# A 32-expert layer with shared experts first and token-major last products, and six local attention depths without a hardware loop

**Trace summary.** One profiled execution on the slowest core, in us unless ns is written; L12 is line 12 of the kernel. 1 busy time (PEld: TensorE's weight loads), 2 busy tenths in 40 slices (PEclk: granted clock), 3 DMA queues, 4 the chain that ended last, 5 costly groups with the idle time before them and its releaser, 6 DMA issues. The chain is left out here.

```text
span 1654.7 us, 25053 instructions; the slowest of 8 cores (1605.1 to 1654.7 us)
## 1 busy us (share of the span) xinstructions
PE 1314.3 (79%) x8628; PEld 811.6 (49%) x8628; DVE 867.0 (52%) x1912; ACT 792.3 (48%) x1454; POOL 248.0 (15%) x140
## 2 busy tenths in 40 slices
PE   4796869984979888898889989988945487968864
PEld 1784744442546455373553643734722244635843
DVE  4432434434844673956839538566324595434342
ACT  3212331123857664855748448456423485714342
POOL 1310000000013430703307006033000000001010
PEclk8775768876979898998998778987755698958795
DMA  2000035002000020020200200202016620400000
GB/s 53 11 1 1 1 98 165 1 2 75 2 1 1 1 81 1 0 80 0 80 0 0 80 0 0 80 0 80 0 38 196 190 85 2 157 1 1 1 1 2
DMA packets 42364, 64.79 MB, mean 39 GB/s; under 512 B 7239, under 2 KB 33729, under 8 KB 40849
## 3 DMA queue, kind: packets, MB, share of 16 engines
q1 hardware_dynamic: 41057, 63.36, 12.4%
q10 hardware_dynamic: 1232, 0.50, 0.1%
HBM read 52.78 MB, written 11.08 MB: 39 GB/s over the span
## 5 line engine op out<-in xcount | busy, mean ns | idle before, releaser
L1899 POOL TENSOR_TENSOR cosed<-cosed,sined 128x1024 f32<-128x1024 f32 (+1 forms) x48 | 106.7, 2223 | 408.0 <-DVE sined L1869 408.0
L1471 PE MATMUL ps<-work,prob 128*128 128x128 f32 (+1 forms) x768 | 123.5, 287 | 17.6 <-ACT prob L1509 10.1
L1471 PEld LDWEIGHTS ps<-work,prob 128*128 128x128 f32 (+1 forms) x768 | 97.4, 150 | 59.1 <-ACT prob L1509 36.7
L1739 PE MATMUL ps<-Wqkv,shifted 128*128 128x512 f32 x192 | 111.4, 716 | 18.9 <-PEq L145 18.1
L1810 ACT COPY values<-ps 64x512 f32<-64x512 f32 x192 | 111.4, 580 | 11.4 <-PE ps L1748 9.5
L1748 PE MATMUL ps<-Wqkv,shifted 128*64 128x512 f32 x384 | 111.3, 683 | 3.1 <-ACT values L1810 3.1
L1535 DVE TENSOR_REDUCE top<-ps 128x1 f32<-128x512 f32 (+1 forms) x128 | 72.7, 580 | 62.8 <-PE ps L1462 62.8
L1509 ACT ACTIVATE prob<-ps,top 128x154 f32<-128x154 f32 (+1 forms) x192 | 83.7, 495 | 22.0 <-DVE top L1535 21.5
L1462 PE MATMUL ps<-keys,queries 72*128 72x512 bf16 x128 | 53.2, 426 | 44.7 <-DMA keys<-keys_parts 26.6
L1436 ACT COPY turned<-ps 128x512 f32<-128x512 f32 (+1 forms) x128 | 73.8, 578 | 22.3 <-PE ps L1471 21.8
L1754 PEld LDWEIGHTS ps<-work,cosed 128*128 128x128 f32 x384 | 48.1, 157 | 70.0 <-issue 28.0
(11 more groups left out here) (519 smaller groups left out, 2871.7 us busy)
## 6 DMA issues: line engine op xcount, KB each, us to landing
Wqkv<-in_L_ffn_Wqkv SPq DMA_DIRECT2D x7, 1536.0 KB, 9.1
relative<-rows SPq DMA_DIRECT2D x32, 288.0 KB, 4.9
window<-relative SPq DMA_DIRECT2D x16, 512.0 KB, 6.9
table<-in_c_xpos SPq DMA_DIRECT2D x7, 512.0 KB, 7.2
Wo<-in_L_ffn_Wo SPq DMA_DIRECT2D x6, 512.0 KB, 4.9
gate<-in_L_ffn_gate SPq DMA_DIRECT2D x9, 256.0 KB, 6.7
up<-in_L_ffn_up SPq DMA_DIRECT2D x9, 256.0 KB, 7.2
down<-in_L_ffn_down SPq DMA_DIRECT2D x9, 256.0 KB, 7.7
```

The lines of the kernel that those rows point to most:

```text
L1471: mm = nc.tensor.transpose(turned_at(i)[:, g, k, :], prob[:, i % PR, g, a:a + m], core.const["ident"])
L1739: mm = nc.tensor.matmul(made(kind)[:, BLK * half:BLK * half + BLK], xs[:, WIN + P * t:WIN + P * t + P], Wqkv[:, INNER * kind + BLK * half: ...
L1899: nc.gpsimd.tensor_tensor(cosed[:, s % 4, 0:width], cosed[:, s % 4, 0:width], sined[:, 0:width], ALU.add).then_inc(added, 1)
```

**Timings so far.**

| what | value |
|---|---|
| median time of three runs | 1605.89 us |
| the profiled execution, slowest core (3), its own time and span | 1654.7 us |
| spans of the 8 cores in it | 1605.1 to 1654.7 us |
| mean granted TensorE clock, by core | 0.800 to 0.837 |
| busy: PE, DVE, ACT, POOL | 79%, 52%, 48%, 15% of the span |
| instructions | 25053 |
| queue "instruction" (two): packets, MB | 37 and 38, 0.61 and 0.31 |
| gated<-ps, ACT, 128x512, x36 | 21.5 us busy, mean 597 ns |
| hidden<-ps,gated, DVE, 128x512, x36 | 24.9 us busy, mean 691 ns |

**Reference program.**

```python
def _L0_ffn_ref(x, router_w, router_bias, gate_w, up_w, down_w, sgate_w, sup_w, sdown_w):
    TOPK = 4                                         # of 32 experts
    logits = flat.astype(jnp.float32) @ router_w.T + router_bias
    scores = jax.nn.softmax(logits, axis=-1)
    topk_scores, topk_idx = jax.lax.top_k(scores, TOPK)
    topk_scores = topk_scores / jnp.clip(topk_scores.sum(axis=-1, keepdims=True), 1e-12, None)
    h = jax.nn.silu(jnp.einsum('nd,ehd->neh', flat, gate_w)) * jnp.einsum('nd,ehd->neh', flat, up_w)
    expert_out = jnp.einsum('neh,edh->ned', h, down_w)
    sel = jnp.take_along_axis(expert_out, topk_idx[:, :, None], axis=1)
    out = (sel * topk_scores.astype(flat.dtype)[:, :, None]).sum(axis=1)
    out = out + jax.nn.silu(flat @ sgate_w.T) * (flat @ sup_w.T) @ sdown_w.T

def _L1_ffn_ref(x, Wqkv, q_scale, k_scale, Wo, ln_g, ln_b, W1, b1, W2, b2):
    ...
    for i in range(DEPTH):                           # DEPTH = 6
        x = attn_layer(shift_tokens(x), Wqkv[i], q_scale[i], k_scale[i], Wo[i]) + x
        x = ffn_layer(shift_tokens(x), ln_g[i], ln_b[i], W1[i], b1[i], W2[i], b2[i]) + x
    return x
```

**Change tried.** In the expert layer everything from the logits on stands in one stage. The weights of all experts are fetched at its start, the shared ones first. TensorE runs the logits, then the 4 shared experts, then the 32 routed ones. The routing steps of VectorE stand between its operations for the shared experts. The down product of a routed expert takes the hidden values as stationary operand, in four products of 128 tokens, so tokens lie on partitions; VectorE multiplies each by its token's weight, a column, and adds it to a running total in SBUF. The total is turned back by four products with the identity and added to the shared experts' bank. `top_weights` and `spread_rows` are no longer called here. In the local attention layer a Python loop writes six depths, the last without the fetch of a next depth's weights, and the empty stages before the loop and at the end of each depth are gone.

```diff
--- before.py
+++ after.py
@@ -1201,8 +1201,9 @@
 
 def l0_ffn(core):
 
+
     nc, io = core.nc, core.io
-    E, SH = 32, 4
+    E, SH, TOP = 32, 4, 4
     x = core.xT
     with ExitStack() as mem:
         sb = lambda shape, name="work", dtype=F32: core.buffer(mem, shape, name, dtype)
@@ -1210,79 +1211,132 @@
         router, rbias = core.weights("router", mem, l0_ffn_weights)
         fetch_experts = lambda g: core.fetch(f"experts{g}", [(t[:, g:g + 4, :], io["L0_ffn_" + n][:, g:g + 4, :])
                                                             for t, n in ((gate, "gate"), (up, "up"), (down, "down"))])
-        fetch_experts(0)
+        fetch_experts(E)
         core.need("router")
-        logits, w = sb([P, TILES, E], "logits"), sb([P, TILES, E], "weights")
-        with core.stage("logits_done", "logits_out") as (block, logits_done, logits_out):
-            @block.tensor
-            def _(pe):
-                for t in range(TILES):
-                    mm = nc.tensor.matmul(core.bank(0)[:, E * t:E * t + E], x[:, P * t:P * t + P], router, start=True, stop=True)
-                mm.then_inc(logits_done, 1)
-
-            @block.vector
-            def _(dve):
-                dve.wait_ge(logits_done, 1)
-                nc.vector.tensor_tensor(logits, core.bank(0)[:, 0:E * TILES].rearrange("p (t e) -> p t e", e=E),
-                                        rbias.unsqueeze(1).broadcast_to([P, TILES, E]), ALU.add).then_inc(logits_out, 1)
-        pick = sb([96, E, P], "pick", BF16)
-        top_weights(core, logits, E, 4, True, w, pick)
-        parts = spread_rows(core, mem, w, E)
-
-        U, R = E + SH, E
-        act_out, hidden = sb([P, 2, BLK], "gated"), sb([P, 2, BLK], "hidden")
-        for g in range(4, E + SH, 4):
+        for g in range(0, E, 4):
             fetch_experts(g)
         core.start_ahead()
-        with core.stage("inner_done", "silu_done", "hidden_ready", "down_done", "dve_step") as \
-                (block, inner_done, silu_done, hidden_ready, down_done, dve_step):
+        logits, rest, w = sb([P, TILES, E], "logits"), sb([P, TILES, E], "rest"), sb([P, TILES, E], "weights")
+        m, best = sb([P, TILES], "row"), sb([P, TILES, 8], "best")
+        RING, LAG = 4, 2
+        gated, hidden, total = sb([P, 2, BLK], "gated"), sb([P, RING, BLK], "hidden"), sb([P, TILES, P], "total")
+
+        U = SH + E
+        expert = lambda i: E + i if i < SH else i - SH
+        with core.stage("logits_done", "shifted", "exp_done", "route_step", "inner_done", "silu_done", "hidden_ready", "shared_done", "down_done",
+                        "weighted", "x_added") as \
+                (block, logits_done, shifted, exp_done, route_step, inner_done, silu_done, hidden_ready, shared_done, down_done, weighted, x_added):
             @block.tensor
             def _(pe):
                 def inner(i):
-                    if i % 4 == 0:
-                        pe.wait_ge(*core.fetched[f"experts{i}"])
+                    if expert(i) % 4 == 0:
+                        pe.wait_ge(*core.fetched[f"experts{expert(i)}"])
                     if i >= 2:
                         pe.wait_ge(hidden_ready, i - 1)
-                    nc.tensor.matmul(core.bank(i % 2), gate[:, i, :], x, start=True, stop=True)
-                    mm = nc.tensor.matmul(core.bank(2 + i % 2), up[:, i, :], x, start=True, stop=True)
-                    if i < R:
-                        mm = nc.tensor.matmul(core.bank(4 + i % 2), pick[:, i, :], parts, start=True, stop=True)
-                    mm.then_inc(inner_done, 1)
+                    nc.tensor.matmul(core.bank(i % 2), gate[:, expert(i), :], x, start=True, stop=True)
+                    nc.tensor.matmul(core.bank(2 + i % 2), up[:, expert(i), :], x, start=True, stop=True).then_inc(inner_done, 1)
 
                 def outer(i):
                     pe.wait_ge(hidden_ready, i + 1)
-                    nc.tensor.matmul(core.bank(6), down[:, i, :], hidden[:, i % 2, :], start=(i == 0),
-                                     stop=(i == U - 1)).then_inc(down_done, 1)
-
+                    if i < SH:
+                        nc.tensor.matmul(core.bank(6), down[:, expert(i), :], hidden[:, i % RING, :], start=(i == 0), stop=(i == SH - 1)).then_inc(shared_done, 1)
+                        return
+                    r = i - SH
+                    if r >= 2:
+                        pe.wait_ge(weighted, r - 1)
+                    for t in range(TILES):
+                        mm = nc.tensor.matmul(core.bank(4 + r % 2)[:, P * t:P * t + P], hidden[:, i % RING, P * t:P * t + P], down[:, expert(i), :],
+                                              start=True, stop=True)
+                    mm.then_inc(down_done, 1)
+
+                for t in range(TILES):
+                    mm = nc.tensor.matmul(core.bank(7)[:, E * t:E * t + E], x[:, P * t:P * t + P], router, start=True, stop=True)
+                mm.then_inc(logits_done, 1)
                 inner(0)
-                for i in range(1, U):
+                for i in range(1, SH + 1):
                     inner(i)
                     outer(i - 1)
-                outer(U - 1)
+                for i in range(SH + 1, SH + LAG):
+                    inner(i)
+                for i in range(SH + LAG, U):
+                    inner(i)
+                    outer(i - LAG)
+                for i in range(U - LAG, U):
+                    outer(i)
+                pe.wait_ge(weighted, E)
+                for t in range(TILES):
+                    mm = nc.tensor.matmul(core.bank(6)[:, P * t:P * t + P], total[:, t, :], core.const["ident"], start=False, stop=True,
+                                          skip_group_check=True)
+                mm.then_inc(shared_done, 1)
 
             @block.scalar
             def _(act):
+                act.wait_ge(shifted, 1)
+                nc.scalar.activation(logits, logits, ACT.Exp).then_inc(exp_done, 1)
                 for i in range(U):
                     act.wait_ge(inner_done, i + 1)
                     if i >= 2:
                         act.wait_ge(hidden_ready, i - 1)
-                    nc.scalar.activation(act_out[:, i % 2, :], core.bank(i % 2), ACT.Silu).then_inc(silu_done, 1)
+                    nc.scalar.activation(gated[:, i % 2, :], core.bank(i % 2), ACT.Silu).then_inc(silu_done, 1)
 
             @block.vector
             def _(dve):
-                link = chained(dve, dve_step)
-                for i in range(U):
+                link = chained(dve, route_step)
+                per = lambda a: a.unsqueeze(2).broadcast_to([P, TILES, E])
+
+                def hide(i):
                     dve.wait_ge(silu_done, i + 1)
-                    if i >= 2:
-                        dve.wait_ge(down_done, i - 1)
-                    ins = nc.vector.tensor_tensor(hidden[:, i % 2, :], core.bank(2 + i % 2), act_out[:, i % 2, :], ALU.mult)
-                    if i < R:
-                        link(ins)
-                        ins = nc.vector.tensor_tensor(hidden[:, i % 2, :], core.bank(4 + i % 2), hidden[:, i % 2, :], ALU.mult)
-                    ins.then_inc(hidden_ready, 1)
-
-                dve.wait_ge(down_done, U)
-                link(nc.vector.tensor_tensor(x, core.bank(6), x, ALU.add))
+                    if SH <= i - RING:
+                        dve.wait_ge(down_done, i - RING - SH + 1)
+                    elif i >= RING:
+                        dve.wait_ge(shared_done, i - RING + 1)
+                    nc.vector.tensor_tensor(hidden[:, i % RING, :], core.bank(2 + i % 2), gated[:, i % 2, :], ALU.mult).then_inc(hidden_ready, 1)
+
+                def weigh(r):
+                    dve.wait_ge(down_done, r + 1)
+                    if r >= 1:
+                        dve.wait_ge(weighted, r)
+                    for t in range(TILES):
+                        out, column = core.bank(4 + r % 2)[:, P * t:P * t + P], w[:, t, r:r + 1]
+                        if r == 0:
+                            ins = nc.vector.tensor_scalar(total[:, t, :], out, column, None, ALU.mult)
+                        else:
+                            ins = nc.vector.scalar_tensor_tensor(total[:, t, :], out, column, total[:, t, :], ALU.mult, ALU.add)
+                    ins.then_inc(weighted, 1)
+
+                dve.wait_ge(logits_done, 1)
+                link(nc.vector.tensor_tensor(logits, core.bank(7)[:, 0:E * TILES].rearrange("p (t e) -> p t e", e=E),
+                                             rbias.unsqueeze(1).broadcast_to([P, TILES, E]), ALU.add))
+                link(nc.vector.reduce_max(m, logits, AX))
+                nc.vector.tensor_tensor(logits, logits, per(m), ALU.subtract).then_inc(shifted, 1)
+                dve.wait_ge(exp_done, 1)
+                link(nc.vector.reduce_sum(m, logits, AX))
+                link(nc.vector.reciprocal(m, m))
+                link(nc.vector.tensor_tensor(logits, logits, per(m), ALU.mult))
+                hide(0)
```

(29 more changed lines are left out.)

**Outcome.** Run time went down by 1.0%.

The changed kernel took 1594.36 us (median of 20 runs; the lowest 1587.27), the kernel before 1617.87 us in the 20 runs beside them (the lowest 1602.14). Both medians hold runs in which one die had a lower clock; with those left out the ratio is 0.9897, with a 95% interval of 0.9870 to 0.9923, that is 1.03% or about 16.6 us less. The prediction was 1588 us, 18 us less than 1605.9. On another chip the same kernel came to 0.9902 (0.9858 to 0.9945).

The account below looks back on a forecast made before the run. The prediction took the 32-expert layer as bound first by the routing chain, then by TensorE. 1605.9 less 12 us (expert layer: 8 and 7 saved, 3 added) and 6 us (depths) gave 1588 us, range 1571 to 1603.

Parts of the forecast that it names:

- The start: Expert layer, logits to first expert product: with routing behind the shared experts it starts when its weights land, some 8 us less.
- The spreading product and the narrow products: Routed experts: dropping the spreading product saves about 0.27 us each, four 128-wide products add 0.05; net 0.2 times 32, 7 us.
- The end: End of the expert layer: last accumulation (1.3 us), four 128-wide products (1.1 us) and two hand-overs add 3 us.
- The narrow products don't hide their weight loads: Routed experts, strongest way to end slower: 128-wide products take 2 us per expert instead of 1.1, 30 us, time 1618 us.
- The depths: Local attention, borders between depths: of 1.66 us pause about 0.7 would remain; writing six depths out saves 1 us each, 6 us.
- room in the half-clock stretches of the depths: Local attention: the half-clock stretch after each depth's start may shrink with the pause; room below the forecast, no size given.
- I expect no stall from the longer program: Local attention with six depths written out: the longer program is expected to cause no stall; no time set aside.
- 12 and 6 us: The two gains summed: the expert layer gains 12 us, the written-out depths of the local attention 6 us.

**Why the prediction came out, and what it didn't see.**

The main cause of the 16.6 us is the expert layer: from the logits to its last addition it went from 118.1 to 106.0 us at the full clock, 12 us, as predicted. The written-out depths give about 3 us at most, half of what was predicted. The 2 to 5 us that remain are granted clock or chance, and no run assigns them, so the closeness of the number is partly luck. (At an equal granted clock the whole change is worth 11 to 13 us, an estimate from the spans of single cores: 1585.5 or 1588.7 against 1599.4 us.) Whole-kernel ratios alone would not show this cause: with only the depths written out the ratio was 0.9876 (0.9817 to 0.9936), no worse than that of the whole change. It is the times at an equal clock that tell the two apart.

- **The start, predicted 8 us.** The first expert product follows the logits after 5.8 us instead of 14.6, 8.8 less. The prediction let it start when its weights land, and the trace names that transfer as the releaser. It did not say which half of the edit does it. With TensorE held until the routing was done, but in the same stage, the first product started 8.0 us after the logits, 2 us later, and the layer was 2 to 3 us longer. So most of the 8.8 us are stages and spreading steps that no longer exist, and only about 2 are the overlap with the shared experts.
- **The spreading product and the narrow products, predicted 0.27 less 0.05 us per expert, 7 us.** The period fell from 2.79 to 2.61 us, 0.18 times 32 or 5.8 us. With such a product put back the period was 2.83 us and the layer 7.5 us longer. The price of 0.27 us was taken at a granted clock of 0.81; at the full clock the product takes 0.22.
- **The end, predicted 3 us more.** From the first expert product to the last addition the layer went from 103.5 to 100.2 us; with 5.8 us off the periods, the end and the first periods cost 2.6 us more. In the trace the way from the last down product to the last addition grew from 1.85 to 4.25 us.
- **The narrow products don't hide their weight loads, 30 us.** This was the way to a slower kernel. The eight instructions take 0.90 us of a period, the 512-wide product took 0.86, so the loads are hidden and it did not happen.
- **The depths, predicted 1 us each, 6 in all.** The pause at a border fell from 2.1 to 1.0 us (1.3 at one border of the five). But the six depths together took 627 us in the changed kernel (mean of eight cores) and 630 us in a kernel whose hardware loop ran without fetching its body again (mean of the six cores with the full clock): only 3 us, since the depths themselves came out longer by 2 to 3 us. With the old expert layer and written-out depths they took 631 us, no gain at all, so between nothing and 3 us is what the traces show. The prediction also saw room in the half-clock stretches of the depths; they didn't shrink (76.0 us in all at 0.50 in the changed kernel, 76.8 with the loop, means of the cores just named). The step "I expect no stall from the longer program" is where this may lie: TensorE's instructions are now fetched in each depth. That this fetching is what makes the depths longer was not shown.
- **What the sum took for granted.** It added 12 and 6 us as if the two halves were independent. They are not. With the new expert layer and the old hardware loop, the kernel took 1.013 times the time of before, although the expert layer had gained its 12 us where the clock was full. The new layer adds 346 TensorE instructions ahead of the loop, and where the loop body then lies TensorE's branch takes 3.3 to 3.9 us instead of 0.2 and the body is fetched again in every depth. With 90 idle instructions alone ahead of the old loop the branch was as slow, and the depths took 648 us instead of 630; with 166 more ahead of the loop behind the new expert layer it was 0.21 us again. So writing out the depths is worth 3 us at most against the loop of before, and about 25 us (627 against 652) against the loop as the new expert layer would have left it. The page before held a sign that there was something to lose, which the prediction read past: the instruction queue q8 moved 37 packets for more than 18,000 executed TensorE instructions, so the loop body was resident, that is, it ran again without being fetched again.

The time was met although this step was missing from the prediction, because the change carries the cure for its own side effect. That, too, was luck and not foresight.

The Trainium skill, "Runtime: NRT & Kernel Launch", section "Instruction fetch mechanics", says that instructions are fetched in blocks of 16 KiB, 256 each, that TensorE's store holds 2048 of them, and that a taken branch whose target isn't there waits for a fetch. The traces agree with the block (18416 instructions, 72 packets) and with the wait (3.3 to 3.9 us). The same section says that the window is two blocks; the loop of before contradicts that, as its 1737 TensorE instructions, nearly seven blocks, ran five more times without one fetch. The rule that decides which places are good stays open: of 256 offsets two were tried, each in two kernels, 221 (resident) and 55 (not). From 55 the body of 1737 ends at 1792, which is 7 times 256, so it may be the end of the body on a block border that matters; that was not tried, and neither was a modulus other than 256.

The new expert layer with the old loop lost 1.3%, about 22 us. The slow loop accounts for 22 us in the depths (652 against 630), the expert layer gives 12 back, and 10 are left. The other 12 are granted clock, by an estimate from the spans: over cores granted 0.83 up to 0.84 this kernel took 1621.6 us (mean of 6) against 1613.1 for the kernel before beside it (mean of 12), only 8.5 more, but its cores were granted 0.816 on average and the others 0.828. In its profile four cores had two depths at 0.81 and the other four the whole expert layer. Why it was granted less stays open.

**What to carry to other kernels.**

Before two edits are priced one by one, see whether one of them moves a hardware loop that the other removes or keeps: a loop's price can hang on the count of instructions ahead of it, and the page shows it in the packets of the instruction queues and in "issue" idle time at the loop's top. When a kernel slows after an edit that has nothing to do with the loop, look there too. Where a granted clock differs between runs, compare parts, or cores, that were granted the same: here two edits with nearly the same ratio (0.988 and 0.990) were worth about 3 us and 11 to 13 us at an equal clock. In a stretch that TensorE fills, read gaps between starts at the same granted clock, and price a removed product by that and not by its duration.

**What the runs showed of the hardware.**

- TensorE's branch back to the loop's top took 0.21 us with the body resident and 3.3 to 3.9 us with it not, with the same 1737 instructions in the body.
- A wait that is already met isn't free on TensorE: 90 such instructions made the way from the expert layer to the first depth about 8 us longer (198.2 us, mean of eight cores, where it was 190.1), 166 about 17 us (207.4, where it was 190.3): 0.09 to 0.10 us each. In the timeline they start 0.105 us apart.
- Besides TensorE's two levels of 1.2 and 2.4 GHz (0.5 and 1.0) the rows show a granted clock of 0.81. It lasted 100 us and more in dense stretches, on some cores of one execution and not on others. It took the expert layer from 106 to 125 us, more than the whole change is worth.
